# A four-layer graph network: edge sums as 32-column matmuls, one GpSimd power per node tile, and wide matmuls ahead of two node stages

**Profiler page.** One profiled execution on the slowest core, in us unless ns is written; L12 is line 12 of the kernel. 1 busy time (PEld: TensorE's weight loads), 2 busy tenths in 40 slices (PEclk: granted clock), 3 DMA queues, 4 the chain that ended last, 5 costly groups with the idle time before them and its releaser, 6 DMA issues. The chain is left out here.

```text
span 6764.6 us, 184764 instructions
## 1 busy us (share of the span) xinstructions
PE 6293.3 (93%) x57917; PEld 5078.3 (75%) x57917; DVE 4284.8 (63%) x11616; ACT 2374.0 (35%) x6454; POOL 4152.3 (61%) x4226
## 2 busy tenths in 40 slices
PE   6999999989999997999999999999288799999999
PEld 3788888777778776888888888888277448888887
DVE  5455555434444446999999999999488753333333
ACT  2122222211221224777777777777200121111111
POOL 1677777567777766777777777777000116666665
PEclk9999999989998987999999999999699559999999
DMA  1344444344444433333333333333167014444443
GB/s 60 110 121 125 123 123 122 108 117 127 127 127 125 127 104 88 96 96 95 97 96 95 95 97 96 95 95 96 53 184 193 4 47 115 116 115 115 114 115 97
DMA packets 735110, 719.51 MB, mean 106 GB/s; under 512 B 248938, under 2 KB 594266, under 8 KB 734338
## 3 DMA queue, kind: packets, MB, share of 16 engines
q1 hardware_dynamic: 546818, 396.43, 20.6%
q0 software_dynamic: 188160, 321.38, 19.0%
HBM read 557.59 MB, written 159.75 MB: 106 GB/s over the span
## 5 line engine op out<-in xcount | busy, mean ns | idle before, releaser
L892 POOL DMA_INDIRECT l_edge_g<-node_table,l_edge_idx x2352 | 2270.6, 965 | 1293.5 <-issue 941.6
L939 PEld LDWEIGHTS l_edge_win_ps<-l_edge_hot,l_edge_prod 128*128 128x128 f32 (+2 forms) x14112 | 1309.7, 149 | 214.3 <-issue 173.3
L939 PE MATMUL l_edge_win_ps<-l_edge_hot,l_edge_prod 128*128 128x40 f32 (+2 forms) x14112 | 1438.2, 255 | 32.1 <-DVE sums_T L752 20.4
L957 ACT ACTIVATE l_edge_h<-l_edge_h_ps 128x256 f32<-128x256 f32 (+1 forms) x784 | 342.3, 437 | 2752.1 <-PE l_edge_h_ps L913 2539.6
L1853 POOL DMA_INDIRECT att_g_dst<-node_table,att_ends x784 | 879.2, 1121 | 238.9 <-issue 238.9
L993 DVE TENSOR_TENSOR l_edge_prod<-l_edge_w_ps,l_edge_g 128x512 f32<-128x512 f32 x588 | 405.8, 690 | 956.8 <-PE l_edge_w_ps L920 826.8
L1851 POOL DMA_INDIRECT att_g<-node_table,att_ends x784 | 809.7, 1033 | 267.5 <-issue 238.1
L752 DVE TENSOR_TENSOR sums_T<-sums_T,l_edge_win_ps 128x160 f32 x588 | 189.3, 322 | 877.2 <-PE l_edge_win_ps L943 688.4
L1873 PE MATMUL att_turn<-ident,sums_T 128*128 128x128 f32 (+1 forms) x4704 | 689.3, 282 | 37.3 <-ACT sums_T L1958 30.2
L920 PEld LDWEIGHTS l_edge_w_ps<-l_edge_wo,l_edge_h 64*128 64x128 f32 (+1 forms) x4704 | 503.5, 190 | 287.4 <-issue 284.0
L1958 ACT ACTIVATE sums_T<-att_turn 128x512 f32<-128x512 f32 (+1 forms) x1176 | 660.4, 593 | 112.0 <-PE att_turn L1873 106.0
(11 more groups left out here) (272 smaller groups left out, 10097.0 us busy)
## 6 DMA issues: line engine op xcount, KB each, us to landing
l_edge_hot<-hot_tiles SPq DMA_DIRECT2D x392, 320.0 KB
hot_tiles<-l_edge_hot SPq DMA_DIRECT2D x196, 320.0 KB, 2.3
l_messages<-att_rows SPq DMA_DIRECT2D x196, 320.0 KB, 2.5
sum_msg<-l_messages SPq DMA_DIRECT2D x196, 320.0 KB, 3.5
l_edge_g<-node_table,l_edge_idx POOLq DMA_INDIRECT x2352
att_ea<-in_edge_attr_T SPq DMA_DIRECT2D x196, 64.0 KB
att_g<-node_table,att_ends POOLq DMA_INDIRECT x784
att_g_dst<-node_table,att_ends POOLq DMA_INDIRECT x784
```

Of the source, the lines that this page charges most:

```text
L892: pool.indirect_dma_start(g[s][:, t, :], None, rows_of, bass.IndirectOffsetOnAxis(idx[s][:, t:t + 1], 0)).then_inc(fetched[s], 16)
L939: nc.tensor.matmul(at, q[:, t, lo:lo + width], to[:, t, kinds, :], start=t == 0, stop=t == TG - 1)
```

**Starting point.**

- measured, median of 3: 6778.57 us
- the profiled execution: 6767.01 us, span 6764.6 us, granted clock 0.944
- PE busy: 6293.3 us, 93% (57917 matmul instructions)
- DVE, ACT, POOL busy: 63%, 35%, 61%
- gathers of the edge stages, L892, POOL: 2352, 965 ns each, 2270.6 us
- sums, L939 PE and L943 PE: 14112 each, mean 255 and 204 ns (pipelined)
- eight weight matmuls, L920, of one group: 0.92 us in layer 1 (64 rows, alternating halves), 1.57 us in layer 3 (100 rows)
- layer-0 node pass, 58 to 165 us: PE busy 102.52 of 107 us; two 64x128 matmuls (L464) 0.79 us, where the same shape in the tail of layer 1 (L1140) takes 0.48 us

**Reference program.**

```python
h = jnp.maximum(_layernorm(x, axis=-1), 0.0)
x1s, x1v = ...                              # linear maps of h, per node
weight = act(edge_attr @ W_fc1) @ W_fc2     # 192 weights per edge (layer 0: three matrices)
w0, w1, w2, w3 = ...                        # 64, 64, 32, 32
gs, gv = x1s[edge_src], x1v[edge_src]
mid0a = w0 * gs * e_s
mid0b = w3 * (jnp.einsum('euc,ec->eu', gv, e_v) / SQRT3)
mid1a = w1[:, :, None] * gs[:, :, None] * e_v[:, None, :]
mid1b = w2[:, :, None] * gv * e_s[:, :, None]
agg = jax.ops.segment_sum(concat(mid0a, mid0b, mid1a, mid1b), edge_dst, num_segments=n)
x = x + linear_maps(agg, h)                 # layer 1: cos/sin mix of the two
```

**Patch.** The edge sums are cut into matmuls of 32 stationary columns, which go to the four 32-partition strips of the window's PSUM bank in turn: 40 matmuls (each two instructions) a group where there were 24. The rows of the mixed sums move with them, and the tail's third matmul reads 128 rows. In layers 0 and 1 `scales`, `v2` and `scales_h` become arrays with a column per tile (`var`, `scale`, `bias`, `minus_mean`); GpSimd makes only the power, in layer 1 one instruction for the two norms of neighbouring tiles, which come a quarter to half a turn later; ScalarE makes the bias. Six 512-column matmuls are put into `node_pass` and `post_l2` at step 2.

```diff
-                                sums = [(win[:, 0:W], S0, P, slice(0, 1)), (win[0:SC, W:(1 + XYZ) * W], S1, SC, slice(1, 1 + XYZ)),
-                                        (win[SC:MID, W:2 * W], V0 + 2 * VC, VC, slice(0, 1))]
-                                for at, lo, width, kinds in sums:
-                                    for t in range(TG):
-                                        nc.tensor.matmul(at, q[:, t, lo:lo + width], to[:, t, kinds, :], start=t == 0, stop=t == TG - 1)
-                                for c in range(XYZ):
-                                    lo = V3 + c * VC
-                                    for t in range(TG):
-                                        ins = nc.tensor.matmul(win[SC:MID, 2 * W:3 * W], q[:, t, lo:lo + VC], to[:, t, 1 + c, :],
-                                                               start=c + t == 0, stop=c + t == XYZ + TG - 2)
+                                def add(n, block, t, lo, kind, kinds=1, opens=False):
+
+                                    return nc.tensor.matmul(win[n * VC:(n + 1) * VC, block * W:(block + kinds) * W],
+                                                            q[:, t, lo:lo + VC], to[:, t, kind:kind + kinds, :],
+                                                            start=opens, stop=True, skip_group_check=True)
+
+                                for t in range(TG):
+                                    for n in range(2):
+                                        add(n, 1, t, S1 + n * VC, 1, XYZ, opens=t == 0)
+                                for t in range(TG):
+                                    add(3, 2, t, V3, 1, opens=t == 0)
+                                    add(0, 0, t, S0, 0)
+                                    add(3, 2, t, V3 + VC, 2)
+                                    add(1, 0, t, S0 + VC, 0)
+                                    add(3, 2, t, V3 + 2 * VC, 3)
+                                    add(2, 0, t, V0, 0, opens=t == 0)
+                                    add(3, 0, t, V0 + VC, 0)
+                                    ins = add(2, 1, t, V0 + 2 * VC, 0)
                                 ins.then_inc(summed, 1)
...
-            nc.vector.tensor_scalar(mv[:, 1:2], mv[:, 1:2], EPS, None, ALU.add).then_inc(done, 1)
-
-        def stream_scale(pool, settled, t, mv, half, scale, bias, rooted):
-
-            nc.gpsimd.tensor_tensor(scale, mv[:, 1:2], half, ALU.pow).then_inc(rooted, 1)
-            gate(pool, settled, (rooted, 2 * t + 1))
-            nc.gpsimd.tensor_scalar(bias, mv[:, 0:1], scale, -1.0, ALU.mult, ALU.mult).then_inc(rooted, 1)
+            nc.vector.tensor_scalar(var, mv[:, 1:2], EPS, None, ALU.add).then_inc(done, 1)
+            nc.vector.tensor_scalar(minus_mean, mv[:, 0:1], -1.0, None, ALU.mult).then_inc(done, 1)
...
+            def set_bias(self, act, bias, minus_mean, scale, count, t):
+                nc.scalar.activation(bias, minus_mean, ACT.Copy, scale=scale).then_inc(count, 1)
+                act.wait_ge(*self.settled)
+                act.wait_ge(count, t + 1)
...
             def pool(self, pool, i, s, r):
-                if (t := tile_of(i, s, r, 1, 5)) is not None:
-                    sc = self.scales_h
-                    at_least(pool, self.h_done, (t + 1) * self.KH)
-                    at_least(pool, self.tile_ready, 2 * t)
-                    nc.gpsimd.tensor_tensor(sc[:, 0:2], self.v2[:, :], self.half[:, :], ALU.pow).then_inc(self.h_rooted, 1)
-                    gate(pool, self.settled, (self.h_rooted, 2 * t + 1))
-                    nc.gpsimd.tensor_scalar(sc[:, 2:3], self.mv_h[:, 0, 0:1], sc[:, 0:1], -1.0, ALU.mult, ALU.mult).then_inc(self.h_rooted, 1)
-                if (t := tile_of(i, s, r, 2, 4)) is not None:
-                    at_least(pool, self.done, (t + 1) * self.KX)
-                    at_least(pool, self.h_ready, t)
-                    stream_scale(pool, self.settled, t, self.mv, self.half[:, 0:1], self.scales[:, 0:1], self.scales[:, 1:2], self.rooted)
+                t, former = tile_of(i, s, r, 2, 4), tile_of(i, s, r, 2, 5)
+                if t is not None or former is not None:
+                    at = t if t is not None else NT
+                    lo, hi = 0 if t is not None else 1, 3 if former is not None else 1
+                    if t is not None:
+                        at_least(pool, self.done, (t + 1) * self.KX)
+                    if former is not None:
+                        at_least(pool, self.h_done, (former + 1) * self.KH)
+                    nc.gpsimd.tensor_tensor(self.of(self.scale, at, lo, hi - lo), self.of(self.var, at, lo, hi - lo),
+                                            self.half[:, lo:hi], ALU.pow).then_inc(self.rooted, 1)
...
-        def warm_up(bank):
+        def warm_up(bank, moving=x):
 
 
             for _ in range(6):
-                nc.tensor.matmul(bank[:, 0:512], ident[:, :], x[:, 0:512])
+                nc.tensor.matmul(bank[:, 0:512], ident[:, :], moving[:, 0:512])
...
                         def step(i, s, r):
+                            if isinstance(i, int) and i == 2:
+                                warm_up(spare_ps, dst_rel)
...
                         def step(i, s, r):
+                            if isinstance(i, int) and i == 2:
+                                warm_up(ps[3][:, 0, :], dst_rel)
```

More of the change, by code:

```diff
@@ L370, in node_pass @@
                 ps_v = [psum(ctx, f"{tag}_ps_v{s}", [P, 512]) for s in range(2)]
+                spare_ps = psum(ctx, f"{tag}_spare_ps", [P, 512])
                 zeroed = sem(ctx, f"{tag}_zeroed")
@@ L753, in add_window, with stream_stats @@
                                     ALU.add).then_inc(added, 1)
-        def stream_stats(dve, settled, k, row, stat, mv, done):
+        def stream_stats(dve, settled, k, row, stat, mv, var, minus_mean, done):
             gate(dve, settled, (done, k))
@@ L1063, in post_sums @@
                 nc.tensor.matmul(vectors, self.sums[0:MID, 1, :], self.w1[0:MID, :], start=False, stop=False)
-                nc.tensor.matmul(whole, self.sums[0:MID, 2, :], self.w2[0:MID, :], start=False, stop=False)
+                nc.tensor.matmul(whole, self.sums[:, 2, :], self.w2[:, :], start=False, stop=False)
                 nc.tensor.matmul(last, self.sums[0:SC, 3, :], self.top[0:SC, :], start=False, stop=True).then_inc(self.posted, 1)
@@ L1081, in make @@
                 self.mv = sbuf(ctx, f"{tag}_tail_mv", [P, 2])
-                self.half = sbuf(ctx, f"{tag}_tail_half", [P, 2])
-                self.scales = sbuf(ctx, f"{tag}_tail_scales", [P, 4])
+                self.half = sbuf(ctx, f"{tag}_tail_half", [P, 3])
+                self.var = sbuf(ctx, f"{tag}_tail_var", [P, NT + 1, 3])
+                self.minus_mean = sbuf(ctx, f"{tag}_tail_minus_mean", [P, NT])
+                self.scale = sbuf(ctx, f"{tag}_tail_scale", [P, NT + 1, 3])
+                self.bias = sbuf(ctx, f"{tag}_tail_bias", [P, NT])
+                self.biased = sem(ctx, f"{tag}_tail_biased")
                 self.coef = sbuf(ctx, f"{tag}_tail_coef", [P, NT])
@@ L1097, in make, with of @@
                 self.more(ctx, tag)
+            def of(self, stat, t, n=0, k=1):
+                return stat[:, ds(t, 1), n:n + k].rearrange("p o k -> p (o k)")
+            def set_bias(self, act, bias, minus_mean, scale, count, t):
+                nc.scalar.activation(bias, minus_mean, ACT.Copy, scale=scale).then_inc(count, 1)
+                act.wait_ge(*self.settled)
+                act.wait_ge(count, t + 1)
             def load_maps(self, sp, scalar_maps, vector_maps):
@@ L1108, in load_last @@
                 sp.wait_ge(self.w_zeroed, 4)
-                for w, rows in ((self.w0, slice(0, SC)), (self.w2, slice(SC, MID))):
-                    sp.dma_start(w[rows, 0:1], A[first][rows, :]).then_inc(self.w_loaded, 16)
-                    sp.dma_start(w[rows, 1:1 + SC], A[scalars][rows, :]).then_inc(self.w_loaded, 16)
+                for w, rows, at in ((self.w0, slice(0, SC), slice(0, SC)), (self.w2, slice(SC, MID), slice(MID, P))):
+                    sp.dma_start(w[at, 0:1], A[first][rows, :]).then_inc(self.w_loaded, 16)
+                    sp.dma_start(w[at, 1:1 + SC], A[scalars][rows, :]).then_inc(self.w_loaded, 16)
                 sp.dma_start(self.top[0:MID, :], A[vectors]).then_inc(self.w_loaded, 16)
@@ L1121, in place_last @@
             def place_last(self, dve):
-                rows = self.w2[SC:MID, 0:1 + SC]
-                nc.vector.tensor_scalar(rows, rows, row_scale[SC:MID, 0:1], None, ALU.mult).then_inc(self.w_ready, 1)
+                rows = self.w2[MID:P, 0:1 + SC]
+                nc.vector.tensor_scalar(rows, rows, 3.0 ** -0.5, None, ALU.mult).then_inc(self.w_ready, 1)
                 dve.wait_ge(self.w_zeroed, 4)
@@ L1153, in build @@
         class TailL0(NodeTail):
-            KD, PREP = 5, 5
+            KD, PREP = 6, 5
             def more(self, ctx, tag):
+                self.small = sbuf(ctx, f"{tag}_tail_small", [P, 1])
```

(92 more changed lines are left out.)

**After the run.** Run time went down by 6.2%.

The changed kernel takes 6360.25 us (median of 8 runs, 6354.49 to 6367.91) against 6777.01 us before (8 runs beside it): ratio 0.9384, 95% interval 0.9373 to 0.9395. The profiled execution has a span of 6353.4 us, 411.2 us less than before.

A forecast was written before the change was run, and what follows sets the result against it. TensorE was taken to bound edge layers 0 and 3, GpSimd layer 1, with GpSimd's gathers and remaining detours next. Edge stages save 343 us and warm-ups some 70: 6778 - 413 = 6365 us, range 6270 to 6540.

The forecast's parts named there:

- TensorE sets layers 0 and 3, GpSimd layer 1: Edge stages before the change: TensorE, always busy, sets 5.8 and 6.05 us a group; GpSimd's gathers and detours set layer 1's.
- Neighbours in different strips overlap, at about 0.030 us an instruction and 2.4 us a group: Edge sums: 80 instructions alternating between strips overlap, 0.8 us less per group; without overlap 4.4 us, about 7410 us in all.
- Layer 3 at 5.3 us a group: Layer-3 edge stage: period falls from 6.05 to 5.3 us a group, 0.75 us saved in each of 196 groups.
- GpSimd's four gathers, 5.0 us a group, as the new floor: Edge stages: four gathers of 0.95 + 0.30 us a group, whatever TensorE does; the saving runs into this plus remaining detours.
- Layer 0 at 5.3 us: Layer-0 edge stage: period falls from 5.8 to 5.3 us a group, 0.5 us saved in each of 196 groups.
- Layer 1 at 5.35 us: Layer-1 edge stage: period falls from 5.85 to 5.35 us a group, 0.5 us saved in each of 196 groups.
- The estimate of 1.0 to 1.3 us for the one combined power: GpSimd's tail: what is left of its detours, one power without its bias, costs 1.0 to 1.3 us per four groups.
- Warm-ups, 70 us: Layer-0 and layer-3 node passes: warm-ups cure slow matmuls and bring some 70 us, VectorE taking over as the limit.
- The total, 6365 us forecast: Whole kernel: 6778 - 413 = 6365 us, 6270 to 6540; chances 0.90 faster, 0.02 the same, 0.08 slower.

**Why the prediction was right, and where its terms were not.**

The kernel went from 6777.0 to 6360.3 us, and the main cause is the overlap of matmuls that write different 32-partition strips: the edge sums of a group went from 3.14 to 1.84 us. With the same 40 matmuls ordered strip by strip the sums of a group took 3.15 us in place of 1.84 and the kernel 6687.8 us (one run); with the old shapes put back it took 6644.6 us (one run). Added in steps, the new sums alone bring 6780.1 to 6508.9 us, 271 us; GpSimd's shorter tail with ScalarE's biases another 122 (to 6386.5); the warm-ups the last 26. By the profiled spans these steps are 256, 122 and 33 us. The order matters for this split: GpSimd's part pays in layer 0 for the most part only once the sums are short.

- **TensorE sets layers 0 and 3, GpSimd layer 1: right.** With short sums and GpSimd's old tail, layer 3 gained 200 us, layer 1 only 10. With the old sums and GpSimd's new tail, layer 1 kept its whole gain, 1142.0 to 1086.5 us.
- **Neighbours in different strips overlap, at about 0.030 us an instruction and 2.4 us a group: the mechanism was right, the gain sized too small.** It is 0.023 us, 1.84 us a group. The Trainium skill's page TensorEngine Tiling (Array Packing), section Key Properties, says that tiles operate independently, each loading and multiplying in parallel with the others; the trace agrees, with 1.84 against 3.15 us for the same instructions.
- **Layer 3 at 5.3 us a group: mis-sized by that term.** The prediction does not say which engine its 5.3 us stands on; its 0.8 us off the 6.05 before leave TensorE at 5.25, above GpSimd's 5.0. With 1.84 us TensorE would come to about 4.75 (an estimate: 6.05 less 3.14 - 1.84), so GpSimd takes over at 5.0. The gain is 200 us where 147 were forecast (196 x 0.75).
- **GpSimd's four gathers, 5.0 us a group, as the new floor: right.** Layer 3 stands at 978.9 / 783 = 1.250 us a gather.
- **Layer 0 at 5.3 us: right in the sum.** 99 us measured, 98 forecast (196 x 0.5). Part of it is luck: the one power delayed the gathers by about 0.75 us per four groups where 1.0 to 1.3 were estimated, and some 25 us of longer distances between other gathers, half of them one wait near the start of the layer, made up for it.
- **Layer 1 at 5.35 us: mis-sized.** 55.5 us in place of 98. The estimate of 1.0 to 1.3 us for the one combined power left out that it must wait for the later of its two inputs. GpSimd idles for 1.28 and 1.02 us before two powers in a row, for VectorE's statistics of the former tile, and the gathers queue behind it. With the power one group later the wait is gone, layer 1 takes 1037.6 us and the kernel 6323.9 us.
- **Warm-ups, 70 us: mis-sized.** They are worth 26 us by the medians and 33 by the spans, all from the layer-0 node pass (99.9 to 63.2 us); from the last gather of layer 1 to the first of layer 3 it is 3050.0 us with them and without. The step that failed was that the layer-3 pass would hold full speed until VectorE limits it. It fell back at about 5219 us, some 20 us after the six matmuls. Windows of the changed kernel, the first in the layer-0 pass, the others in the layer-3 pass (us; busy us and instructions of PE, PEld, DVE, ACT, POOL; granted clock, DMA share, GB/s):

```profile
90.00:124.00 34.00, 33.83 (x174) 23.21 (x173) 27.93 (x118) 24.75 (x84) 0.00 (x0) 1.00 0.23 70
...
5200.00:5210.00 10.00, 8.84 (x31) 4.16 (x30) 8.16 (x35) 4.94 (x17) 0.00 (x0) 1.00 0.08 25
5210.00:5220.00 10.00, 8.25 (x27) 4.02 (x27) 8.71 (x38) 3.59 (x12) 0.00 (x0) 0.94 0.14 41
5220.00:5230.00 10.00, 10.00 (x21) 4.31 (x19) 6.04 (x26) 2.75 (x9) 0.00 (x0) 0.50 0.08 25
```

  In the layer-0 pass TensorE was busy nearly all the time and kept full speed. In the layer-3 pass it soon waited for VectorE in each tile, 8.25 of 10 us busy, and then the granted clock went to 0.50, the 1.2 GHz level, and stayed, though TensorE was then busy for 10.00 of 10 us. The clock fell when TensorE waited; that the waits made it fall was not tested.

  In the layer-0 pass the granted clock is not to be trusted alone. With the warm-ups taken out it reads 1.00 there too (first row), while a pair of matmuls takes 0.79 us (second row); in the changed kernel the pair takes 0.48 us (third row). There the durations tell the speed:

```profile
58.00:165.00 107.00, 102.52 (x294) 66.48 (x294) 47.13 (x198) 43.60 (x147) 0.00 (x0) 1.00 0.12 38
91.48 0.79 PE L465 MATMUL l_ps_s<-l_w_s,l_tile_T 64*128 64x128 f32 x2
100.12 0.48 PE L467 MATMUL l_ps_s<-l_w_s,l_tile_T 64*128 64x128 f32 x2
```

- **The total, 6365 us forecast and 6360 measured, is closer than its terms, and that is luck.** Layer 3 gave 53 us more than forecast, layer 1 about 42 less, the node passes about 33 less (37 of 70), and stage ends and the attention layer 19 that were not forecast.

**What to carry to other kernels.**

The matmuls with 32 stationary columns were not cheap here because they are narrow (3.15 us a group in strip order, 3.14 for the old wide ones); they were cheap when neighbours wrote different partition strips (1.84 us). So order them so that no strip gets two in a row without need. Before pricing a faster engine, find the next floor, here a gather cadence that no change of TensorE touches, and stop the gain there. An instruction that merges two inputs waits for the later of them: on an engine that also issues gathers, put it late enough in program order.

**What the runs showed of the hardware that was not expected.**

Matmuls of a later strip start ahead of earlier ones in the program. In the kernel with the sums put back into their old shapes, the last block of 32-column matmuls (L942) writes another strip than the 32-column ones ahead of it (L938). The loop of L942 comes after all of L938 in the program, yet the timeline of TensorE has them alternate where both are 32 columns wide and go to different strips:

```profile
6002.02 2.24 PE L938 MATMUL l_edge_win_ps<-l_edge_hot,l_edge_prod 128*128 128x40 f32 x21
6004.06 0.22 PE L942 MATMUL l_edge_win_ps<-l_edge_hot,l_edge_prod 128*32 128x40 f32 x1
6004.09 0.20 PE L938 MATMUL l_edge_win_ps<-l_edge_hot,l_edge_prod 128*32 128x40 f32 x1
6004.12 0.21 PE L942 MATMUL l_edge_win_ps<-l_edge_hot,l_edge_prod 128*32 128x40 f32 x1
...
6005.04 1.10 PE L911 MATMUL l_edge_h_ps<-l_edge_ea,l_edge_wi 10*100 10x512 f32 x2
```

Moving that one block to another strip was enough to bring these sums from 3.14 to 6005.04 - 6002.02 = 3.02 us. Over 196 groups this is an estimated 24 us; layer 3 took 17 us less with them than before the change (1162.4 and 1179.2 us).

In the sums the mean distance of 80 instructions was 0.023 us. Within one strip the 40-column ones start 36 ns apart; in different strips two starts can lie 7 ns apart (5707.238 and 5707.245). The Trainium skill's page TensorE: Matmul & The Clock Gate, section "Wait — 56ns, not 53.3ns?", says that two starts never come closer than about 25 ns however small the matmul. The trace agrees within one strip and not across strips, where 7 ns were seen and the 23 ns mean, with 16 instructions of 120 columns in it, lies below that; there the measurement decides.
